# A layer's values projected once per token in six steps and laid into attention blocks by transfers; query and key scales moved into ScalarE's copies; one square and one norm product per unit

## The chip, the cores and the metric

The kernel runs as one program on the eight cores of one Trainium2 chip. Each core has five engines with an instruction stream each: TensorE (PE, matmuls; its weight loads are listed as PEld), VectorE (DVE), ScalarE (ACT), GpSimd (POOL) and SyncE (SP, which here only issues transfers). Streams run in order and wait for one another on semaphores. The metric is the device time of the slowest core in microseconds.

## The reference

The input x has four sequences of 1024 tokens of width 128. The output is x plus two branches, both applied to the normalised x. Branch A is one attention with 16 heads of width 8. Branch B, which the change concerns, is six layers; each is an attention block and a gated feed-forward block with residuals:

```python
for i in range(DEPTH):
    x = attn_layer(shift_tokens(x), Wqkv[i], q_scale[i], k_scale[i], Wo[i]) + x
    x = ffn_layer(shift_tokens(x), ln_g[i], ln_b[i], W1[i], b1[i], W2[i], b2[i]) + x
...
q = l2norm(q) * qs
k = l2norm(k) * ksc
q = q * cos * scale + rotate_half(q) * sin * scale
k = k * cos * inv + rotate_half(k) * sin * inv
out = local_attention(q, k, v)
```

There are 16 heads of width 64. `local_attention` cuts the sequence into windows of 32; a query sees its own window and the 32 tokens before it. `l2norm` divides by the vector's length; `qs` and `ksc` are one factor per channel, and a channel and the one it is rotated with have different factors.

## The kernel before

Each core takes half of one sequence with a halo, 640 tokens, in two **chunks** of 320. Branch A runs first. Branch B then works through 6 layers x 2 chunks x 8 head pairs = 96 **units**. A unit is one pair of heads (128 channels) on one chunk of 320 tokens, in 5 blocks of 64 queries, each against 96 keys.

A software pipeline sets the order. One loop over **slots** is written out for each engine; in slot s the engine does the projection of unit s, the norm of unit s-1, the scores and softmax of unit s-2, the turn of the probabilities and the product with the values of unit s-3, and the output projection of unit s-4. The eight slots of a chunk are called slot 0 to slot 7; the feed-forward steps of a chunk are spread over slots 3 to 7 of the next chunk (`at_ffn`).

A unit's way: PE projects keys into the PSUM bank `pk` and queries into `pq` (L1038, three products, since weights and tokens are split in a high and a low part). ACT copies them to `raw` (L911, L913). The sums of squares need both squared: POOL squares the keys out of `raw` (L703), ACT the queries out of `pq` (L918), PE adds up over a head into `pq` (L1047), ACT takes Ln and Exp (L923, L929) into `rinvc`. SP issues two transfers that swap neighbouring partitions of `raw` into `swp` (L653), and four that spread `rinvc` over the channels into `rinv` (L662). DVE multiplies `raw` and `swp` with the rotation table (L776), POOL adds the two (L707), DVE multiplies by `rinv` once for queries (L785) and once for keys (L786). PE forms the scores (L1056 puts the mask, L1062 the products).

The rotation table holds position and channel factor together. So DVE makes it anew for each layer and chunk, four steps per chunk in slots 0 to 3 of the chunk before (`make_table`, L747).

The values are projected per block: `V_STEPS` lists 5 blocks x 2 halves of the heads, ten steps per chunk. Each step projects the 96 keys of a block, so that the 32 keys two blocks share are projected twice; ACT copies the result into `vals` (L960). `V_SLOTS` = (2, 2, 1, 2, 2, 0, 1, 0) says how many steps a slot has. The first step of a slot goes through `pk` before the sums of squares, the second through `pturn` at the slot's end (L1115).

On DVE the order in a slot is: table step, softmax maximum and subtraction (L792, L796) of unit s-2, first rotation product of unit s, feed-forward steps, norm of unit s-1, softmax sum and reciprocal, second rotation product of unit s. The scores of a slot wait for the norm of the slot before.

## Time and profile before

| | |
|---|---|
| median of the runs shown | 1013.68 us (two runs, 1008.9 and 1018.46) |
| the profiled execution | 1018.71 us, of which the slowest core's span is 1017.1 us |
| spans of the eight cores | 998.2 to 1017.1 us |
| branch A, and what goes before it | 0 to about 283 us |
| the 96 slots of branch B | first projection at 284.9 us, last at 973.6 us |
| the last feed-forward block and the output | to 1017.1 us |
| TensorE's granted clock | 0.94 of full speed over the span |

A slot is 7.2 us long on average. The rows below are from the slowest core. In a timeline row the first number is the start and the second the duration, in us; a bracket at its end gives the idle time of the engine before it and what ended it. The first key projection of a slot (L1038, `pk<-x_high,wqk_high`) serves as the slot's mark.

### The profile page before, as it was taken

The page shows a single profiled execution, that of the slowest core. Times are in us where ns is not written, and L with a number is a line of the kernel's source. Part 1 is how long each engine was busy: PE and PEld are TensorE (multiplying, and loading weights), DVE is VectorE, ACT ScalarE, POOL GpSimd, SP SyncE. Part 2 cuts the span into 40 slices and gives each one's busy share as a digit, 9 for nine tenths or more (in the row PEclk, how much of TensorE's full clock was granted, in tenths as well). Part 3 has the DMA queues.
Part 4 walks back from the last instruction along what each step waited for, and adds up shares of the span by engine and source line. Part 5 has one row for each costly group of instructions (what it writes and reads, how often), then busy time and mean ns, then how long its engine had stood idle before and what let it go on. Part 6 is the DMA issues. An engine that isn't in the chain of part 4 may idle for free.

```text
span 1017.1 us, 25441 instructions; the slowest of 8 cores (998.2 to 1017.1 us)
## 1 busy us (share of the span) xinstructions
PE 830.6 (82%) x7548; PEld 517.4 (51%) x7548; DVE 751.6 (74%) x1145; ACT 595.0 (58%) x1279; POOL 487.5 (48%) x422
## 2 busy tenths in 40 slices
PE   0443888797658899898999998898989998899994
PEld 0300322222236666666666665666666666666662
DVE  6553667673186798879887888878887898877872
ACT  0200554545555577676867677676857777576752
POOL 9000312112156576547665576546665576655540
PEclk9955899989978999999999999999999999999997
DMA  3068000000033444434443344333533344323320
GB/s 85 25 118 170 2 2 1 2 2 1 1 89 111 116 119 142 117 92 118 141 113 111 102 118 142 110 99 105 155 103 112 90 127 128 92 85 93 95 63 14
DMA packets 69660, 89.28 MB, mean 88 GB/s; under 512 B 11272, under 2 KB 52888, under 8 KB 69272
## 3 DMA queue, kind: packets, MB, share of 16 engines
q1 hardware_dynamic: 69528, 87.65, 31.7%
q8 instruction: 67, 1.10, 0.5%
q14 instruction: 65, 0.53, 0.2%
HBM read 23.07 MB, written 1.63 MB: 24 GB/s over the span
## 4 chain that ended last, share of the span: by engine, by line
PE 20%; issue 13%; DVE 13%; POOL 8%; DMA 6%; SPq 6%; ACT 5%; DVEq 1%; ACTq 0%; POOLq 0%
SPq L662 4%; DMA swp<-raw 4%; POOL sq L703 4%; PE pq L1047 3%; PE pscore L1062 3%; DMA rinv<-rinvc 3%; DVE den L802 2%; POOL rot L707 2%; POOL prob L711 2%; PE pk L1038 2%; PE pout L1097 2%; DVE kn L786 2%; DVE rot L776 2%; DVE qn L785 2%; PE pturn L1081 1%
## 5 line engine op out<-in xcount | busy, mean ns | idle before, releaser
L711 POOL TENSOR_TENSOR prob<-prob,rec 128x480 f32<-128x480 f32 x96 | 128.2, 1336 | 236.0 <-DVE rec L804 236.0
L707 POOL TENSOR_TENSOR rot<-rot,swp 128x640 f32<-128x640 f32 x96 | 153.5, 1599 | 32.7 <-DVE swp L776 30.5
L374 ACT ACTIVATE a_work<-a_pS 128x640 f32<-128x640 f32 x128 | 88.4, 704 | 128.9 <-PE a_pS L430 127.2
L264 POOL TENSOR_TENSOR a_diag<-a_work,a_misc 128x128 f32<-128x128 f32 x80 | 36.6, 457 | 196.7 <-ACT a_work L374 193.0
L315 DVE TENSOR_REDUCE a_halfmax<-a_pG 128x1 f32<-128x512 f32 x120 | 79.2, 688 | 51.4 <-PE a_pG L407 50.0
L776 DVE TENSOR_TENSOR rot<-raw,table 128x640 f32<-128x640 f32 x96 | 101.1, 1053 | 19.1 <-ACT raw L913 18.3
L776 DVE TENSOR_TENSOR swp<-swp,table 128x640 f32<-128x640 f32 x96 | 84.6, 881 | 24.9 <-DMA swp<-raw 23.6
L1062 PE MATMUL pscore<-kn,qn 64*64 64x96 f32 x1920 | 101.7, 250 | 0.0
L1047 PE MATMUL pq<-sq,consts 128*64 128x320 f32 x384 | 73.9, 460 | 33.1 <-POOL sq L703 32.9
L1062 PEld LDWEIGHTS pscore<-kn,qn 64*64 64x64 f32 x1920 | 83.2, 134 | 23.8 <-issue 23.8
L703 POOL TENSOR_TENSOR sq<-raw 128x320 f32<-128x320 f32 x96 | 87.6, 912 | 15.8 <-ACT raw L911 15.2
L911 ACT ACTIVATE raw<-pk 128x320 f32<-128x320 f32 x96 | 42.0, 438 | 90.6 <-PE pk L1038 89.4
L923 ACT ACTIVATE lnss<-pq,epsc 128x320 f32<-128x320 f32 x96 | 50.5, 526 | 71.8 <-PE pq L1047 71.1
L1097 PEld LDWEIGHTS pout<-probt,vals 96*64 96x64 f32 x1920 | 71.9, 138 | 30.5 <-issue 20.7
L785 DVE SCALAR_TENSOR_TENSOR qn<-rinv,rot 128x320 f32<-128x320 f32 x96 | 73.5, 766 | 18.5 <-DMA rinv<-rinvc 17.1
L792 DVE TENSOR_REDUCE negm<-pscore 128x5 f32<-128x480 f32 x96 | 62.7, 653 | 20.9 <-PE pscore L1062 19.8
L1097 PE MATMUL pout<-probt,vals 96*64 96x64 f32 x1920 | 75.6, 224 | 1.2 <-ACT probt L944 1.2
L796 DVE TENSOR_TENSOR below<-pscore,negm 128x480 f32<-128x480 f32 x96 | 63.1, 658 | 17.2 <-DVE negm L792 17.0
L430 PE MATMUL a_pS<-a_qstack,a_kstack 128*128 128x320 bf16 x256 | 59.4, 318 | 19.0 <-DMA a_qstack<-m_scr 17.0
L941 ACT ACTIVATE probt<-pturn 96x512 f32<-96x512 f32 x96 | 57.7, 601 | 28.9 <-PE pout L1086 28.7
L1107 PE MATMUL py<-ot,wo 128*128 128x320 f32 x192 | 67.7, 434 | 0.7 <-ACT ot L951 0.7
L1081 PE MATMUL pturn<-consts,prob 128*96 128x128 f32 x384 | 58.8, 276 | 10.2 <-POOL prob L711 8.7
(165 smaller groups left out, 1930.6 us busy)
## 6 DMA issues: line engine op xcount, KB each, us to landing
swp<-raw SPq DMA_DIRECT2D x192, 160.0 KB, 2.2
rinv<-rinvc SPq DMA_DIRECT2D x384, 80.0 KB, 2.1
raw_w<-in_w_qk SPq DMA_DIRECT2D x24, 256.0 KB, 2.9
raw_w<-in_w_v SPq DMA_DIRECT2D x12, 256.0 KB, 3.6
wo<-in_w_oB SPq DMA_DIRECT2D x24, 128.0 KB, 2.4
w<-in_w SPq DMA_DIRECT2D x6, 384.0 KB, 3.4
base<-in_cB SPq DMA_DIRECT2D x1, 1280.0 KB, 24.8
a_kstack<-part_scr SPq DMA_DIRECT2D x6, 192.0 KB
```

The costliest lines, as they stand in the source:

```text
L315: ins = nc.vector.tensor_reduce(halfmax[0:rows, t, c:c + 1], gbank(n)[0:rows, :], axis=AX.X, op=ALU.max, negate=True)
L374: nc.scalar.activation(prob[:, n % NPROB, :].rearrange("p (c n) -> p c n", c=C), chunks((pS0, pS1)[n % 2]), ACT.Exp, scale=SCALE_A).then_i ...
L703: nc.gpsimd.tensor_tensor(sq[:, 1, :], raw[:, u % 2, 1, :], raw[:, u % 2, 1, :], ALU.mult).then_inc(k_squared, 1)
L707: nc.gpsimd.tensor_tensor(rot[:, u % 2, :, :], rot[:, u % 2, :, :], swp[:, u % 2, :, :], ALU.add).then_inc(rotated, 1)
L711: nc.gpsimd.tensor_tensor(prob[:, u % 2, :, :], prob[:, u % 2, :, :], rec[:, u % 2, :].rearrange("p (b o) -> p b o", o=1).broadcast_to([P, ...
L776: nc.vector.tensor_tensor(dst[:, u % 2, :, :], src[:, u % 2, :, :], table[:, which:4:2, cols], ALU.mult).then_inc(done, 1)
L785: nc.vector.scalar_tensor_tensor(qn[:, u % 2, :], rinv[:, u % 2, 0, :], 1e12, rot[:, u % 2, 0, :], ALU.min, ALU.mult)
L1047: last = nc.tensor.matmul(pq[QB * k:QB * (k + 1), 0:CH], headsum, sq[:, k, :], start=True, stop=True, skip_group_check=True)
L1062: last = nc.tensor.matmul(pscore[QB * h:QB * (h + 1), b * KB:(b + 1) * KB], qn[rows, u % 2, b * QB:(b + 1) * QB], kn[rows, u % NP, key:key ...
L1081: last = nc.tensor.transpose(pturn[0:KB, b * P:(b + 1) * P], prob[:, u % 2, b, :], ident)
L1097: last = nc.tensor.matmul(pout[DB * h:DB * (h + 1), b * QB:(b + 1) * QB], vals[:, b, head:head + DB], probt[:, u % 2, b, h * QB:(h + 1) * ...
L1107: nc.tensor.matmul(py[f % 2][:, 0:CH], wo[:, l % 2, p, :], ot[:, u % 2, :], start=(p == 0), stop=(p == NP - 1), skip_group_check=True).the ...
```

## The change

Four edits, all in branch B:

- **Values.** A chunk's 320 tokens are projected once, as three tiles of 128, 128 and 64 tokens and two halves of the heads: six steps instead of ten, `V_SLOTS` = (2, 1, 0, 1, 1, 1, 0, 0). ACT copies them in token order into a new buffer `vnat`. Three transfers per half lay them out as blocks in `vals` (`lay_values`, issued by SP in slots 1 and 5), and in the second chunk of a layer one per half brings the last 32 tokens of the first chunk (`lay_halo`, in slots 0 and 2).
- **Scales.** The factors of queries and keys are given to ACT's copies as a scale per partition. The table is then the same for all layers: `make_table` and its 48 steps go.
- **One square.** `pq` and `pk` become two banks of one tensor `pqk`. ACT squares both in one instruction, between the copy of the keys and the copy of the queries. POOL's square goes. The sums of squares land in `pk`, and are issued before the values' projection, whose first step now goes through `pq`.
- **One norm product.** Queries and keys lie in one tensor `qkn`; DVE multiplies both by `rinv` in one instruction.

```diff
-        V_STEPS = [(b, h) for h in range(2) for b in range(NB)]
-        V_SLOTS = (2, 2, 1, 2, 2, 0, 1, 0)
+        V_STEPS = [(t, h) for h in range(2) for t in range(VT)]
+        V_SLOTS = (2, 1, 0, 1, 1, 1, 0, 0)
...
+            def vals_free(f, h):
+                if f:
+                    sp.wait_ge(valued, NP * (f - 1) + NP // 2 * (h + 1))
+            def lay_halo(f, h):
+                vals_free(f, h)
+                sp.dma_start(vals[0:WIN, 0, HEADS_OF[h]], vnat[VW[-1] - WIN:VW[-1], VT - 1, HEADS_OF[h]]).then_inc(halo_in[h], 16)
+            def lay_values(f, h):
+                sp.wait_ge(v_taken, NV * f + NV // 2 * (h + 1))
+                vals_free(f, h)
+                cols = HEADS_OF[h]
+                sp.dma_start(vals[WIN:KB, 0:NB:2, cols], vnat[0:QB, :, cols]).then_inc(vals_in[h], 16)
+                sp.dma_start(vals[0:WIN, 2:NB:2, cols], vnat[P - WIN:P, 0:VT - 1, cols]).then_inc(vals_in[h], 16)
+                sp.dma_start(vals[0:KB, 1:NB:2, cols], vnat[P - KB:P, 0:VT - 1, cols]).then_inc(vals_in[h], 16)
             for s in range(NU):
+                f, at = s // NP, s % NP
+                if f % C and at in (0, 2):
+                    lay_halo(f, at // 2)
                 swap(s)
                 spread(s)
+                if at in (1, 5):
+                    lay_values(f, at // 4)
...
-                nc.gpsimd.tensor_tensor(sq[:, 1, :], raw[:, u % 2, 1, :], raw[:, u % 2, 1, :], ALU.mult).then_inc(k_squared, 1)
...
-                nc.vector.scalar_tensor_tensor(qn[:, u % 2, :], rinv[:, u % 2, 0, :], 1e12, rot[:, u % 2, 0, :], ALU.min, ALU.mult)
-                nc.vector.scalar_tensor_tensor(kn[:, u % NP, at:at + CH], rinv[:, u % 2, 1, :], 1e12, rot[:, u % 2, 1, :],
+                nc.vector.scalar_tensor_tensor(qkn[:, q:k + 1:k - q, at:at + CH], rinv[:, u % 2, :, :], 1e12, rot[:, u % 2, :, :],
                                                ALU.min, ALU.mult).then_inc(qk_ready, 1)
...
-                if new is not None and NP <= s and s // NP + 1 < NF and s % NP < 4:
-                    make_table(s // NP + 1, s % NP)
...
-                nc.scalar.activation(raw[:, u % 2, 1, :], pk[:, 0:CH], ACT.Copy).then_inc(raw_ready, 1)
+                l = layer(u)
+                nc.scalar.activation(raw[:, u % 2, 1, :], pk[:, 0:CH], ACT.Copy, scale=scales[:, l, 1:2]).then_inc(raw_ready, 1)
                 act.wait_ge(projected, 2 * u + 2)
-                nc.scalar.activation(raw[:, u % 2, 0, :], pq[:, 0:CH], ACT.Copy).then_inc(raw_ready, 1)
...
-                nc.scalar.activation(sq[:, 0, :], pq[:, 0:CH], ACT.Square).then_inc(q_squared, 1)
+                nc.scalar.activation(sq[:, :, :], pqk[:, :, 0:CH], ACT.Square).then_inc(squared, 1)
+                nc.scalar.activation(raw[:, u % 2, 0, :], pq[:, 0:CH], ACT.Copy, scale=scales[:, l, 0:1]).then_inc(raw_ready, 1)
...
-                nc.scalar.activation(vals[:, b, h * half:(h + 1) * half], bank[0:KB, :], ACT.Copy).then_inc(v_taken, 1)
+                nc.scalar.activation(vnat[0:VW[t], t, HEADS_OF[h]], bank[0:VW[t], :], ACT.Copy).then_inc(v_taken, 1)
...
+                if new is not None:
+                    sum_squares(new)
                 if fills > 0:
-                    pe.wait_ge(raw_ready, 2 * s + 1)
-                    project_values(n, pk)
+                    pe.wait_ge(raw_ready, 2 * s + 2)
+                    project_values(n, pq)
                 if (f := at_ffn(s, 5)) is not None:
                     pregate(f, 0)
-                if new is not None:
-                    sum_squares(new)
```

PE's stream, the second half of a slot 1 (unit 33), before:

```order
L1107 MATMUL py<-ot,wo 128x320 [waits ot_ready]
L1115 MATMUL pk<-wv_high,x_high 96x512 [waits raw_ready,w_split]
L1115 MATMUL pk<-wv_high,x_low 96x512
L1115 MATMUL pk<-wv_low,x_high 96x512
L1047 MATMUL pq<-sq,consts 64x320 [waits q_squared,k_squared]
L1047 MATMUL pq<-sq,consts 64x320
L1097 MATMUL pout<-probt,vals 64x64 [waits taken]
L1097 MATMUL pout<-probt,vals 64x64 x9
L1115 MATMUL pturn<-wv_high,x_high 96x512 [waits taken,w_split]
L1115 MATMUL pturn<-wv_high,x_low 96x512
L1115 MATMUL pturn<-wv_low,x_high 96x512
```

The same stretch of the changed kernel (`pqk` holds both banks):

```order
L1117 MATMUL py<-ot,wo 128x320 [waits ot_ready]
L1054 MATMUL pqk<-sq,consts 64x320 [waits squared]
L1054 MATMUL pqk<-sq,consts 64x320
L1125 MATMUL pqk<-wv_high,x_high 64x512 [waits raw_ready,w_split]
L1125 MATMUL pqk<-wv_high,x_low 64x512
L1125 MATMUL pqk<-wv_low,x_high 64x512
L1107 MATMUL pout<-probt,vals 64x64 [waits taken]
L1107 MATMUL pout<-probt,vals 64x64 x9
```

The sums of squares now stand right behind the output projection, with nothing between them and the wait for ACT's square, and the slot's second projection of values is gone.

SP's stream of the changed kernel from slot 1 to slot 2 in the second chunk of the first layer; `vals<-vnat` are the new transfers, the one from 32 partitions alone is the halo:

```order
L660 DMA swp<-raw 64x640 [waits raw_ready,rotated]
L660 DMA swp<-raw 64x640
L669 DMA rinv<-rinvc 64x320 [waits rinvc_ready,qk_ready]
L669 DMA rinv<-rinvc 64x320 x3
L686 DMA vals<-vnat 64x3x512 [waits v_taken,valued]
L687 DMA vals<-vnat 32x2x512
L688 DMA vals<-vnat 96x2x512
L640 DMA wo<-in_w_oB 128x2x128
L679 DMA vals<-vnat 32x512 [waits valued]
L660 DMA swp<-raw 64x640 [waits raw_ready,rotated]
L660 DMA swp<-raw 64x640
```

Four transfers of values stand ahead of slot 2's swap on the one queue, and the last of them waits for `valued`, PE's product with the values in that same slot.

## Rows read from the trace of the kernel before

**Rows 1.** The page, part 1: busy time, share of the span, instructions.

```profile
PE 830.6 (82%) x7548; PEld 517.4 (51%) x7548; DVE 751.6 (74%) x1145; ACT 595.0 (58%) x1279; POOL 487.5 (48%) x422
```

**Rows 2.** The timeline of PE, slots 0, 1 and 2 of a first chunk.

```profile
515.30 0.41 PE L1038 MATMUL pk<-x_high,wqk_high 128*128 128x320 f32 x1
...
517.25 0.61 PE L1081 MATMUL pturn<-consts,prob 128*96 128x128 f32 x4 [0.80 <-POOL prob L711]
...
519.41 0.76 PE L1047 MATMUL pq<-sq,consts 128*64 128x320 f32 x4 [0.20 <-POOL sq L703]
...
520.68 0.47 PE L1115 MATMUL pturn<-wv_high,x_high 128*96 128x512 f32 x1
...
523.47 0.41 PE L1038 MATMUL pk<-x_high,wqk_high 128*128 128x320 f32 x1
...
528.59 0.47 PE L1115 MATMUL pturn<-wv_high,x_high 128*96 128x512 f32 x1
...
529.37 0.38 PE L1056 MATMUL pscore<-mask,identb 128*128 128x480 bf16 x1
...
530.65 0.41 PE L1038 MATMUL pk<-x_high,wqk_high 128*128 128x320 f32 x1
...
531.64 0.60 PE L1081 MATMUL pturn<-consts,prob 128*96 128x128 f32 x4
...
532.18 0.70 PE L1107 MATMUL py<-ot,wo 128*128 128x320 f32 x2
...
533.51 0.76 PE L1047 MATMUL pq<-sq,consts 128*64 128x320 f32 x4
```

**Rows 3.** The timeline of PE: starts of slots 3 to 7, and of the next two chunks.

```profile
536.45 0.41 PE L1038 MATMUL pk<-x_high,wqk_high 128*128 128x320 f32 x1
...
544.66 0.41 PE L1038 MATMUL pk<-x_high,wqk_high 128*128 128x320 f32 x1
...
551.74 0.41 PE L1038 MATMUL pk<-x_high,wqk_high 128*128 128x320 f32 x1
...
558.42 0.41 PE L1038 MATMUL pk<-x_high,wqk_high 128*128 128x320 f32 x1
...
565.80 0.41 PE L1038 MATMUL pk<-x_high,wqk_high 128*128 128x320 f32 x1
...
572.39 0.42 PE L1038 MATMUL pk<-x_high,wqk_high 128*128 128x320 f32 x1
...
630.91 0.41 PE L1038 MATMUL pk<-x_high,wqk_high 128*128 128x320 f32 x1
```

**Rows 4.** The timeline of ACT in slot 2 of that chunk.

```profile
531.62 0.44 ACT L911 ACTIVATE raw<-pk 128x320 f32<-128x320 f32 x1 [1.18 <-PE pk L1038]
```

**Rows 5.** The timeline of DVE in the same slot.

```profile
532.63 1.04 DVE L776 TENSOR_TENSOR rot<-raw,table 128x640 f32<-128x640 f32 x1 [0.30 <-ACT raw L913]
...
534.29 0.48 DVE L786 SCALAR_TENSOR_TENSOR kn<-rinv,rot 128x320 f32<-128x320 f32 x1
```

**Rows 6.** The page, part 5: busy us, mean ns; idle before, and releaser.

```profile
L374 ACT ACTIVATE a_work<-a_pS 128x640 f32<-128x640 f32 x128 | 88.4, 704 | 128.9 <-PE a_pS L430 127.2
...
L1047 PE MATMUL pq<-sq,consts 128*64 128x320 f32 x384 | 73.9, 460 | 33.1 <-POOL sq L703 32.9
...
L911 ACT ACTIVATE raw<-pk 128x320 f32<-128x320 f32 x96 | 42.0, 438 | 90.6 <-PE pk L1038 89.4
L923 ACT ACTIVATE lnss<-pq,epsc 128x320 f32<-128x320 f32 x96 | 50.5, 526 | 71.8 <-PE pq L1047 71.1
...
L785 DVE SCALAR_TENSOR_TENSOR qn<-rinv,rot 128x320 f32<-128x320 f32 x96 | 73.5, 766 | 18.5 <-DMA rinv<-rinvc 17.1
```

**Rows 7.** The groups by line, from 140 us on: the table steps.

```profile
L747 DVE TENSOR_SCALAR table<-base,scales 128x320 f32<-128x320 f32 x48 | 42.5, 895 | 0.0
```

**Rows 8.** The page, part 6 (KB each, median us to landing): the swap.

```profile
swp<-raw SPq DMA_DIRECT2D x192, 160.0 KB, 2.2
```

**Rows 9.** The chain that ended last: one swap behind three weight loads.

```profile
727.17 4.13 DMA swp<-raw
```

More of the change, by code:

```diff
@@ L48 @@
 TURN = BANK // P
+VT = -(-CH // P)
+VW = [min(P, CH - t * P) for t in range(VT)]
 NF = L * C
@@ L88, in first_buffers @@
     sb = lambda n, s: ctx.enter_context(nc.sbuf_tensor(n, s, F32))
-    shapes = {"base": [P, 4, W], "consts": [P, CONSTS], "scales": [P, L, 4], "par": [P, L, PAR], "raw_w": [P, RING, SPLIT],
+    shapes = {"table": [P, 4, W], "consts": [P, CONSTS], "scales": [P, L, 2], "par": [P, L, PAR], "raw_w": [P, RING, SPLIT],
               "wo": [P, 2, NP, D], "w1": [P, 2, 2 * DIP], "w2": [P, 2, NJ, D], "wo_a": [P, NG, D], "y": [P, W]}
     first = {n: sb(n, s) for n, s in shapes.items()}
-    for n in ("const_in", "base_in", "wo_in", "ffw_in", "last_in"):
+    for n in ("const_in", "table_in", "wo_in", "ffw_in", "last_in"):
         first[n] = ctx.enter_context(nc.semaphore(n))
@@ L102, in load_first @@
     sp.dma_start(first["par"][:, :, :], a["par"]).then_inc(first["const_in"], 16)
-    sp.dma_start(first["base"][:, :, :], a["cB"]).then_inc(first["base_in"], 16)
+    sp.dma_start(first["table"][:, :, :], a["cB"]).then_inc(first["table_in"], 16)
     for k in range(RING):
@@ L524, in branch_b @@
         sem = lambda n: ctx.enter_context(nc.semaphore(n))
-        table = sb("table", [P, 4, W])
-        base, consts, scales, par, raw_w, wo, w1, w2, wo_a, y = (first[n] for n in (
-            "base", "consts", "scales", "par", "raw_w", "wo", "w1", "w2", "wo_a", "y"))
+        table, consts, scales, par, raw_w, wo, w1, w2, wo_a, y = (first[n] for n in (
+            "table", "consts", "scales", "par", "raw_w", "wo", "w1", "w2", "wo_a", "y"))
         ident, mean_w = (consts[:, i * P:(i + 1) * P] for i in range(2))
@@ L572, in branch_b @@
         v_filled, v_taken = sem("v_filled"), sem("v_taken")
+        vals_in, halo_in = ([sem(f"{what}_in{h}") for h in range(2)] for what in ("vals", "halo"))
         xa_ready, xb_ready = sem("xa_ready"), sem("xb_ready")
@@ L582, in branch_b @@
         LAST_SLOT = NU + 8
-        V_STEPS = [(b, h) for h in range(2) for b in range(NB)]
-        V_SLOTS = (2, 2, 1, 2, 2, 0, 1, 0)
+        V_STEPS = [(t, h) for h in range(2) for t in range(VT)]
+        V_SLOTS = (2, 1, 0, 1, 1, 1, 0, 0)
         NV = len(V_STEPS)
+        HEADS_OF = [slice(h * NP * P // 2, (h + 1) * NP * P // 2) for h in range(2)]
         SPLIT_SLOTS = (1, 2, 3, 5, 6, 7)
@@ L718, in _ @@
                     add_rotated(older)
-                if new is not None:
-                    square_k(new)
                 for k in splits_of(s - 1) if s else ():
@@ L757, in _ @@
                 split_tokens(c)
-                for k in range(4):
-                    make_table(c, k)
             nc.vector.tensor_copy(identb[:, :], ident)
@@ L953, in take_values @@
             def take_values(n, bank):
-                u, (b, h) = n // NV * NP, V_STEPS[n % NV]
-                half = NP * P // 2
+                f, (t, h) = n // NV, V_STEPS[n % NV]
                 act.wait_ge(v_filled, n + 1)
-                if u:
-                    act.wait_ge(valued, u - NP // 2 if h == 0 else u)
-                nc.scalar.activation(vals[:, b, h * half:(h + 1) * half], bank[0:KB, :], ACT.Copy).then_inc(v_taken, 1)
+                if f:
+                    act.wait_ge(vals_in[h], 48 * f)
+                if f % C and t == VT - 1:
+                    act.wait_ge(halo_in[h], 16 * (f // C + 1))
+                nc.scalar.activation(vnat[0:VW[t], t, HEADS_OF[h]], bank[0:VW[t], :], ACT.Copy).then_inc(v_taken, 1)
             def square(f):
@@ L992, in _ @@
                     take_qk(new)
-                if new is not None:
-                    square_q(new)
                 if ending is not None:
@@ L1032, in project_qk @@
                     pe.wait_ge(ln_done, u)
-                    n, fills = v_steps(u - 1)
-                    pe.wait_ge(v_taken, n + min(fills, 1))
                 for k, dst in ((1, pk), (0, pq)):
+                    if u and k == 0:
+                        n, fills = v_steps(u - 1)
+                        pe.wait_ge(v_taken, n + min(fills, 1))
                     for n, (wn, xn) in enumerate(PRODUCTS):
@@ L1062, in score @@
                         last = nc.tensor.matmul(pscore[QB * h:QB * (h + 1), b * KB:(b + 1) * KB],
-                                                qn[rows, u % 2, b * QB:(b + 1) * QB], kn[rows, u % NP, key:key + KB],
+                                                qkn[rows, q_slot(u), WIN + key:WIN + key + QB], qkn[rows, k_slot(u), key:key + KB],
                                                 start=False, stop=True, skip_group_check=True)
@@ L1293, in lay_out @@
     cols = lambda s: np.pad(s, ((0, 0), (0, DIP - DI))).reshape(L, NJ, P).transpose(0, 2, 1)
[L1294 removed]
+    scales = c(np.concatenate([two(qs), two(ks)], 2).transpose(1, 0, 2))
     par = c(np.concatenate([np.asarray(i["L0_ffn_ln_g"])[:, :, None], np.asarray(i["L0_ffn_ln_b"])[:, :, None],
```

54 lines of the change are left out of this document (23 added, 31 removed).

## Prediction

> **What bounds the kernel now.** The shares of busy time come first [rows 1]: PE 82%, DVE 74%. Neither is full, so the time lies in how the engines wait for one another. Branch B has one rhythm, the slot, so the timeline of PE comes next, with the first key projection of each slot as the mark [rows 2, 3]. A first chunk takes 572.39 - 515.30 = 57.1 us, a second one 630.91 - 572.39 = 58.5. The first chunk's slots, 0 to 7, take 8.17, 7.18, 5.80, 8.21, 7.08, 6.68, 7.38 and 6.59 us. The reader is to see that they differ by 2.4 us and why.
>
> PE's own work in a slot, from start to start [rows 2]: scores and projection 529.37 to 531.64, 2.27 us; turn 0.54; output projection and one step of values 1.33, of which the step is 529.37 - 528.59 = 0.78; sums of squares and product with the values 520.68 - 519.41 = 1.27. That is 4.6 us and 0.78 for each step of values, with feed-forward products on top. Slots 4 and 5 show no wait beyond such work, so they are PE's. In slots 0 and 1 PE waits: 0.80 for POOL's probabilities, then for POOL's square. That square ended 32.9 us of PE's idle time over all units [rows 6]. In slot 2 a ring decides: scores, softmax subtraction, rotation product, norm, next scores. The key copy starts 531.62 - 530.65 = 0.97 after the mark [rows 4], the rotation product at 1.98, the norm ends at 534.77 [rows 5], and the next mark comes 536.45 - 534.77 = 1.68 later.
>
> **What the change does, part by part.**
>
> POOL's square and the table steps. Both lie on the path of some slots, none of others. The 48 table steps take 895 ns each [rows 7], in slots 0 to 3, before the softmax of the slot. In slot 0 DVE comes late out of slot 7, so the step delays scores; elsewhere DVE has room. POOL's square goes from slots 0, 1 and 3.
>
> The one square. A copy takes 438 ns; Ln, with a per-partition operand, takes 526 on the same shape [rows 6]. I take +88 ns for each scaled copy (bounds 0 and +88). For the square of 2 x 320 columns I take the 704 ns of an exponential on 640 columns out of PSUM [rows 6]; two squares at a copy's 438 would be the upper bound, 876. Copies overlap their successor by 0.10. So the key copy starts at 0.97, the square at 1.40, the query copy at 2.00 and ends at 2.53. The rotation product waits for it and starts some 0.24 later, as now, at 2.77: **0.79 later** than today's 1.98. The swap starts as much later; it lands in 2.2 us [rows 8], at about 5.5, when DVE gets there.
>
> PE's order. PE is free for the sums of squares at 0.99 + 0.54 + 0.55 = 2.08. The square ends at 2.10 and reaches PE at about 2.3. So each slot gains a new wait of 0.2 us on PE, where a step of values lay before; it is longer where the key copy is late (slots 5 and 6). Ln doesn't come sooner: ACT has the turned probabilities and an exponential ahead of it. Hence `rinv` arrives as today.
>
> Steps of values. Ten steps become six: one less in slots 1 to 4 and 6, one more in slot 5. Whatever its rows, a step streams 512 columns, so each stays at 0.78.
>
> The norm. Two products, 766 ns and 480 [rows 5, 6], become one of 640 columns. The nearest row is the rotation product of 640 columns, 1.04 [rows 5]; the lower bound is the sum of two short ones less one start, about 0.82. I take 0.9.
>
> Laying out. Per half 384 + 128 + 384 KB, 24 times, and 12 halos of 64 KB. The nearest row is a swap behind 832 KB of weight loads, which lands in 4.13 us instead of 2.2 [rows 8, 9], so 1.9 late. A swap that lands by 6.3 costs nothing, since the next rotation product waits until 2.77 anyway: the softmax may start 0.8 late. I count the lays at nothing, with this wait as cover. The halo is different: in slot 2 of a second chunk SP waits for PE's product with the values, until about 4.2, ahead of the swap. The swap lands near 7.5, the next softmax starts 2 us late, 0.8 is covered, and slot 3 is 1.0 longer.
>
> The slots then. A ring slot is 2.77 + a rotation product + a norm + 1.68: with 0.82 and 0.82 it is 6.1, with 1.04 and 1.04 it is 6.5; I take 6.3.
> - Slot 0: PE's 4.6 + 2 x 0.78 + 0.2, and most of its wait for POOL's probabilities (0.80): 7.2 for 8.17.
> - Slot 1: the ring, 6.3 for 7.18. Slot 2: the ring, 6.3 for 5.80, as the rotation product comes later.
> - Slot 3: the ring with two residual adds, about 1.0: 7.2 for 8.21.
> - Slot 4: PE, 7.08 - 0.78 + 0.2 = 6.5. Slot 5: PE, 6.68 + 0.78 + 0.2 = 7.7.
> - Slot 6: a step less, but the wait for a late square: 7.3 for 7.38. Slot 7: the ring with two residual adds, 7.1 for 6.59.
>
> The sum is 55.6 for 57.1. A second chunk takes 1.0 more in slot 3, and I give it 0.2 for the first chunk's better case in slot 5: 56.4 for 58.5. On average -1.8, twelve times: -21.6. The very first chunk waits longer than the rest for the tables and for a weight split ahead of the sums of squares; I give that -3. The profiled execution took 1018.7 us; what lies outside the slots stays. 1018.7 - 24.6 = 994.1. That execution is 5.0 above the median of 1013.7, so the forecast is **989 us** as a median.
>
> **The rivals.**
> - *POOL out of the way* (0.17). Without its square POOL disturbs DVE less: two-input products fall to 0.82, slot 0 loses its wait. For it: the first norm product takes 766 on average, the second, of the same shape, 480 undisturbed. Against it: the addition and the division stay on POOL. Slots 1, 2, 3 and 7 lose 0.2 each, slot 0 loses 0.5: -1.3 per chunk, 973 us.
> - *The ring is the bound, and disturbed* (0.23). The query copy comes 0.79 later in every slot. If rotation product and norm keep the disturbed lengths (1.04 and the two norms' 766 + 480 = 1.25), and the softmax starts late on top, ring slots take 6.8. Four slots by 0.5 is +2.0 per chunk, +24: 1013 us, no change. It decides wherever DVE's way round is longer than PE's 4.6 + 0.2 + steps.
> - *The lays hold the swap* (0.10). Behind 896 KB each of 24 swaps lands 1.9 late, and three more issues precede it on SP. If the cover of 0.8 is already used, because softmax starts late in slots 3 and 6, each costs its 1.9: 24 x 1.9 = 46, so 989 + 46 = 1035 us, slower than before. It decides once swaps in slots 2 and 6 land later than 6.3 after the mark. For it stands the row of 4.13; against it, that slot 6 has its norm late anyway. The Trainium skill (SBUF — State Buffer, Door 1: The DMA port swizzle) says that partitions 0 to 63 reach only half of the ports, 196 GB/s at 1 MiB against 328 for all 128. By an estimate from that page the first transfer of a lay, out of 64 adjacent partitions, would take 2.0 us instead of 1.2, and 24 x 0.8 = 19 us would come on top of the forecast: 1008 us. No row here has such a shape.
> - *The square is not one square's price.* At 876 ns it delays the query copy by 0.17 in ring slots, 4 x 0.17 x 12 = 8 us: 997, inside the forecast's own spread.
>
> **How the numbers follow.** The forecast has 0.50, with a spread of 977 to 1001 from the ring's 6.1 to 6.5. Two per cent of 1013.7 is 20 us, about what a measurement of this kernel can tell, so the line lies at 993.4; of the forecast about 0.38 is below it. Faster: 0.38 + 0.17 = 0.55. Within 2%: 0.12 + 0.23 = 0.35. Slower: 0.10. The range leaves out half of the fastest case and most of the slowest: 968 to 1016.
>
> **What would show it.** Right: PE's wait for POOL's square gone, and one for ACT's square of about 0.2 in its place; the rotation product at about 2.8 after the mark; slots 0, 1 and 3 shorter by about 1, slot 5 longer by about 1, slot 2 of a second chunk with a swap that starts after PE's product with the values. Wrong: swaps of slots 2 and 6 that land after 6.3 with DVE idle before the second rotation product; slots 1 and 2 at 6.8 or more; or all slots near PE's own work.

## The result and the profile after

The changed kernel takes **1093.35 us** (median of 11 runs, 1082.52 to 1107.61) where the kernel before takes 1016.56 on the same chip (10 runs). The ratio is 1.0765, interval 1.0719 to 1.0812: slower by 7.7%, where 989 us had been forecast, with 968 to 1016 as the range. The profiled execution took 1097.59 us, its span is 1096.0. Where some executions of an experiment had one die at a lower clock than the other, the medians given below leave them out.

The page of the changed kernel: part 1, one row of part 2, and the rows of parts 5 and 6 that answer to [rows 1, 5, 6, 8].

```profile
PE 853.2 (78%) x7404; PEld 520.3 (47%) x7404; DVE 679.9 (62%) x1001; ACT 614.4 (56%) x1231; POOL 375.6 (34%) x327
...
PEclk9855999999688889988899999889988989999997
...
L790 DVE TENSOR_TENSOR swp<-swp,table 128x640 f32<-128x640 f32 x96 | 90.2, 940 | 133.9 <-DMA swp<-raw 133.8
...
L922 ACT ACTIVATE raw<-pqk,scales 128x320 f32<-128x320 f32 x96 | 50.5, 526 | 111.5 <-PE pqk L1046 111.5
...
L799 DVE SCALAR_TENSOR_TENSOR qkn<-rinv,rot 128x640 f32<-128x640 f32 x96 | 86.1, 896 | 11.0 <-DMA rinv<-rinvc 10.0
...
L1054 PE MATMUL pqk<-sq,consts 128*64 128x320 f32 x384 | 74.5, 463 | 15.2 <-ACT sq L926 14.5
...
swp<-raw SPq DMA_DIRECT2D x192, 160.0 KB, 2.5
...
vals<-vnat SPq DMA_DIRECT2D x48, 384.0 KB, 4.8
...
vals<-vnat SPq DMA_DIRECT2D x24, 128.0 KB, 4.0
```

Every engine is busy for a smaller share than in [rows 1]. DVE and POOL have less work, but PE, with four steps of values fewer in a chunk, is busy for 853.2 us instead of 830.6 and still idles longer. PE's 32.9 us of waiting for POOL's square [rows 6] are gone, and 14.5 for ACT's square have come, as forecast. New is DVE's wait for the swap: 133.8 us, where the kernel before had 23.6.

The slots say where. The table has the mean distance of PE's slot marks, in us, over the third to the eleventh chunk. Beside before, forecast and after stand three experiments, which are told below: e2 (values projected in ten steps as before, the rest changed), e15 (e2 with the lays as mere traffic) and e5 (the change with its lays issued elsewhere).

| slot | before | forecast | after | e2 | e15 | e5 |
|---|---|---|---|---|---|---|
| first chunks: 0 | 8.16 | 7.2 | 7.11 | 7.48 | 6.94 | 7.51 |
| 1 | 7.18 | 6.3 | 6.32 | 6.61 | 6.68 | 5.81 |
| 2 | 6.19 | 6.3 | 6.69 | 5.86 | 6.14 | 6.86 |
| **3** | 8.10 | 7.2 | **11.24** | 7.10 | **11.22** | 7.34 |
| 4 | 7.08 | 6.5 | 6.70 | 7.16 | 7.66 | 6.38 |
| 5 | 6.82 | 7.7 | 8.76 | 6.81 | 6.74 | 7.99 |
| 6 | 7.71 | 7.3 | 6.99 | 7.36 | 7.36 | 6.98 |
| **7** | 6.60 | 7.1 | **10.12** | 7.02 | **10.30** | 7.29 |
| sum | 57.8 | 55.6 | 63.9 | 55.4 | 63.0 | 56.2 |
| second chunks: 2 | 6.70 | 6.3 | 7.53 | 6.32 | 6.33 | 7.53 |
| **3** | 7.70 | 8.2 | **10.42** | 7.32 | **10.88** | 7.77 |
| 5 | 7.30 | 7.5 | 8.06 | 7.12 | 7.11 | 8.54 |
| **7** | 6.63 | 7.1 | **11.51** | 7.34 | **11.83** | 7.70 |
| sum of all eight | 58.2 | 56.4 | 65.1 | 57.6 | 65.3 | 59.1 |

After minus forecast is 8.3 us in a first chunk and 8.7 in a second, 102 us over twelve; 1093 - 989 is 104. Slots 3 and 7 make 7.1 and 6.6 of it. They are the slots behind the two lays of a chunk.

The chain of the changed kernel that ended last, slots 1 to 3 of a first chunk (marks at 678.61, 684.71 and 690.80), in order of time: start, duration, what.

```profile
685.47 0.59 SPq L669
...
686.21 0.66 SPq L686
...
686.91 0.64 SPq L687
...
687.60 1.35 SPq L688
...
689.06 0.53 SPq L645
...
689.75 1.19 SPq L660
...
690.99 4.96 DMA swp<-raw
...
696.04 0.06 DVE swp L790
...
696.78 0.66 DVE negm L805
...
697.61 0.67 DVE below L809
...
699.15 0.47 DVE xb L824
...
700.28 1.41 PE py L1131 x2
```

After the spread SP issues the three transfers of a lay (L686 to L688) and a weight load, 3.4 us in all. So the swap of slot 2 (L660) is issued 689.75 - 684.71 = 5.04 after its mark; without lays it is 2.58. Then 4.96 pass until it has landed, where [rows 8] have 2.2 from the issue on. DVE gets it 11.33 after the mark. DVE's stream runs in order, so the softmax of slot 3 (L805, L809) and the residual add (L824), on which PE waits, stand behind it.

What PE makes of that: its timeline in slot 3 of the same chunk (start, duration, operation; the bracket is the idle time before and its releaser), and its granted clock by half microseconds (stretch; its length, PE busy; PEclk, DMA share, GB/s).

```profile
689.54 0.36 PE L1063 MATMUL pscore<-mask,identb 128*128 128x480 bf16 x1 [0.51 <-DVE qkn L799]
689.83 1.04 PE L1069 MATMUL pscore<-qkn 64*64 64x96 f32 x20
690.80 0.41 PE L1046 MATMUL pqk<-x_high,wqk_high 128*128 128x320 f32 x1
...
694.57 0.80 PE L1107 MATMUL pout<-probt,vals 96*64 96x64 f32 x20
700.28 1.41 PE L1131 MATMUL py<-xb,consts 128*128 128x320 f32 x2 [4.90 <-DVE xb L824]
701.48 0.61 PE L1063 MATMUL pscore<-mask,identb 128*128 128x480 bf16 x1
702.01 1.86 PE L1069 MATMUL pscore<-qkn 64*64 64x96 f32 x20
703.81 0.63 PE L1046 MATMUL pqk<-x_high,wqk_high 128*128 128x320 f32 x1
```

```profile
695.50:696.00 0.50, 0.00 (x0) 1.00 0.53 133
697.50:698.00 0.50, 0.00 (x0) 0.70 0.78 307
698.00:698.50 0.50, 0.00 (x0) 0.50 0.06 21
704.00:704.50 0.50, 0.50 (x2) 0.50 0.01 3
704.50:705.00 0.50, 0.50 (x5) 0.98 0.00 0
```

The late swap costs twice. PE idles 4.90 us, and in that time the granted clock falls from full (2.4 GHz) to half (1.2 GHz); it comes back only at 704.5. So the score products take 1.86 instead of 1.04 and the mask 0.61 instead of 0.36. From 285 to 960 us, most of the slots, the granted clock is 0.91, in the kernel before 0.99. In slot 7 it is the same with the feed-forward: PE waits for `hid`, which DVE makes behind the late swap of slot 6.

### The profile page after: what moved, and what is told of

The parts are those of the page before. It is cut to its first block, busy times and chain, and to the rows that moved or that the text cites. A ratio compares the mean times of both kernels' runs of the same rounds, so it can differ in the third digit from the quotient of the medians.

```text
span 1096.0 us, 24333 instructions; the slowest of 8 cores (1070.7 to 1096.0 us)
## 1 busy us (share of the span) xinstructions
PE 853.2 (78%) x7404; PEld 520.3 (47%) x7404; DVE 679.9 (62%) x1001; ACT 614.4 (56%) x1231; POOL 375.6 (34%) x327
## 4 chain that ended last, share of the span: by engine, by line
PE 26%; SPq 14%; DMA 10%; issue 9%; DVE 6%; ACT 6%; POOL 1%; DVEq 0%; ACTq 0%; POOLq 0%
DMA swp<-raw 10%; SPq L669 5%; PE pqk L1046 4%; PE pscore L1069 4%; SPq L688 3%; PE px L1161 3%; PE pturn L1088 2%; PE pqk L1125 2%; PE pqk L1054 2%; SPq L660 2%; PE pout L1107 2%; PE py L1117 2%; DVE hid L840 1%; SPq L686 1%; SPq L687 1%
## 5 line engine op out<-in xcount | busy, mean ns | idle before, releaser
L737 POOL TENSOR_TENSOR prob<-prob,rec 128x480 f32<-128x480 f32 x96 | 110.0, 1146 | 332.9 <-DVE rec L817 332.9
L790 DVE TENSOR_TENSOR swp<-swp,table 128x640 f32<-128x640 f32 x96 | 90.2, 940 | 133.9 <-DMA swp<-raw 133.8
L790 DVE TENSOR_TENSOR rot<-raw,table 128x640 f32<-128x640 f32 x96 | 93.0, 969 | 55.8 <-ACT raw L927 55.7
L922 ACT ACTIVATE raw<-pqk,scales 128x320 f32<-128x320 f32 x96 | 50.5, 526 | 111.5 <-PE pqk L1046 111.5
L1069 PE MATMUL pscore<-qkn 64*64 64x96 f32 x1920 | 109.9, 263 | 0.0
L1069 PEld LDWEIGHTS pscore<-qkn 64*64 64x64 f32 x1920 | 90.3, 143 | 23.9 <-issue 23.9
L799 DVE SCALAR_TENSOR_TENSOR qkn<-rinv,rot 128x640 f32<-128x640 f32 x96 | 86.1, 896 | 11.0 <-DMA rinv<-rinvc 10.0
L1107 PEld LDWEIGHTS pout<-probt,vals 96*64 96x64 f32 x1920 | 65.8, 138 | 45.0 <-issue 43.8
L1054 PE MATMUL pqk<-sq,consts 128*64 128x320 f32 x384 | 74.5, 463 | 15.2 <-ACT sq L926 14.5
L1046 PE MATMUL pqk<-x_high,wqk_high 128*128 128x320 f32 x192 | 74.9, 390 | 9.5 <-POOL wqk_low L726 9.5
L944 ACT ACTIVATE prob<-below 128x480 f32<-128x480 f32 x96 | 58.4, 608 | 34.1 <-DVE below L809 33.8
L805 DVE TENSOR_REDUCE negm<-pscore 128x5 f32<-128x480 f32 x96 | 62.7, 653 | 21.1 <-PE pscore L1069 20.8
L809 DVE TENSOR_TENSOR below<-pscore,negm 128x480 f32<-128x480 f32 x96 | 63.1, 658 | 17.2 <-DVE negm L805 17.1
```

The costliest lines, as they stand in the source:

```text
L737: nc.gpsimd.tensor_tensor(prob[:, u % 2, :, :], prob[:, u % 2, :, :], rec[:, u % 2, :].rearrange("p (b o) -> p b o", o=1).broadcast_to([P, ...
L790: nc.vector.tensor_tensor(dst[:, u % 2, :, :], src[:, u % 2, :, :], table[:, which:4:2, cols], ALU.mult).then_inc(done, 1)
L799: nc.vector.scalar_tensor_tensor(qkn[:, q:k + 1:k - q, at:at + CH], rinv[:, u % 2, :, :], 1e12, rot[:, u % 2, :, :], ALU.min, ALU.mult).th ...
L1046: last = nc.tensor.matmul(dst[:, 0:CH], wqk[wn][:, u % NP, k * P:(k + 1) * P], xs[xn][:, f % 2, WIN:WIN + CH], start=(n == 0), stop=(n == ...
L1054: last = nc.tensor.matmul(pk[QB * k:QB * (k + 1), 0:CH], headsum, sq[:, k, :], start=True, stop=True, skip_group_check=True)
L1069: last = nc.tensor.matmul(pscore[QB * h:QB * (h + 1), b * KB:(b + 1) * KB], qkn[rows, q_slot(u), WIN + key:WIN + key + QB], qkn[rows, k_sl ...
```

## The experiments

**Theory Q**: the lays hold the swaps of slots 2 and 6. **Rival R**: the later query copy and the new place of the sums of squares make the loss, and the swap is late because everything is.

### Leaving the lays out, and undoing the values

e1_no_lays keeps the lays of the first chunk only, and no halos; from the second chunk on `vals` holds old data.

```diff
-                if at in (1, 5):
+                if f == 0 and at in (1, 5):
```

> The changed kernel without the transfers that lay the values out, from the second chunk on (the first chunk's blocks are used again, so this leaves out 22 of 24 lays and all halos, and the values are those of chunk one). Theory Q (the lays hold the swap of slots 2 and 6, and with it DVE, ACT and PE in the slot behind): slots 3 and 7, which take 10.4 to 11.5 us in the changed kernel, fall to about 7.2; 22 x 3.8 = 84 us less than 1093, so about 1000 (985 to 1015). Rival R (the query copy that comes 0.8 later and the new place of the sums of squares cost the time): nothing of that changes here, so above 1070.

Measured 1011.55 us, ratio 0.9956 (0.9904 to 1.0007). Q holds, R falls: without the lays the loss of 77 us is gone. But it is not the 989 that the rest of the forecast promised.

e2_old_values projects the values per block in ten steps, straight into `vals`, with the old `V_SLOTS`; scales, square and norm stay changed.

```diff
-        V_STEPS = [(t, h) for h in range(2) for t in range(VT)]
-        V_SLOTS = (2, 1, 0, 1, 1, 1, 0, 0)
+        V_STEPS = [(b, h) for h in range(2) for b in range(NB)]
+        V_SLOTS = (2, 2, 1, 2, 2, 0, 1, 0)
```

> The changed kernel with the values projected per block in ten steps as before, no new transfers; the scales in the copies, the one square, the one norm product and the new place of the sums of squares stay. Theory Q: four steps of 0.78 us per chunk come back on PE, of which slot 4 shows 0.8 and slot 5 gives 0.8 back; about the same as without the lays, 1000 (985 to 1015), so slightly faster than before. Rival R: still 1060 or more.

Measured 999.21 us (three runs, 994.94 to 1004.56), ratio 0.9836 (0.975 to 0.9923). Three of the four edits gain 1.6%. Six steps instead of ten, even with no lay after the first chunk, seem to lose some of that again (e1, 1011.55; the two intervals just overlap).

### Only the lays

e15_only_lays puts the 24 lays into e2 as traffic: same shapes and places, from the constant table into a tensor that nothing reads.

```diff
+                sp.dma_start(spare[WIN:KB, 0:NB:2, :], table[0:QB, 0:VT, 0:BANK]).then_inc(spare_in, 16)
+                sp.dma_start(spare[0:WIN, 2:NB:2, :], table[P - WIN:P, 0:VT - 1, 0:BANK]).then_inc(spare_in, 16)
+                sp.dma_start(spare[0:KB, 1:NB:2, :], table[P - KB:P, 0:VT - 1, 0:BANK]).then_inc(spare_in, 16)
```

> The kernel of e2_old_values (values projected per block in ten steps and copied straight into the blocks) with the 24 lays as traffic alone: SP issues the same three transfers of 384, 128 and 384 KB at the same places, from the constant table into a tensor that nothing reads, and nobody waits for them but the next lay. Theory Q with K: a swap held behind the lays is enough, whatever the projection does; slots 3 and 7 take 10 to 11 us as in the changed kernel, the granted clock over the layers falls to about 0.91, and the median is about 1080 us (1060 to 1092). Rival: the lays hurt only together with the six-step projection (its waits for landed values, its emptier slots); then 1000 to 1015 us.

Measured 1089.23 us, ratio 1.0688 (1.0607 to 1.0768). e2 and e15 ran on two chips, so their ratios are compared: the traffic alone costs 1.0688 - 0.9836 = 0.085 of some 1017 us, 87 us, 3.6 for each lay (the medians as they are differ by 90). Slots 3 and 7 are as long as after the change (table). So the cause is shown by taking it away and by adding it alone. The granted clock from 285 to 960 us is 0.94, against 1.00 in e2; it did not fall to the 0.91 that had been expected. The waits from 300 to 960 us, of e15 and then of e2 (engine, line, releaser: us in total, times, longest):

```profile
DVE swp L779 <- DMA swp<-raw: 109.9, 53, 6.2
...
PE px L1147 <- DVE hid L829: 27.9, 9, 4.7
PE py L1117 <- DVE xb L813: 22.3, 9, 3.5
```

```profile
DVE swp L765 <- DMA swp<-raw: 30.7, 48, 4.0
...
PE px L1133 <- DVE hid L815: 0.3, 1, 0.3
```

When a swap is issued and when its second half lands, mean us after the slot's mark:

| | slot 2, first chunks | slot 2, second | slot 6, first | slot 6, second |
|---|---|---|---|---|
| e2 | 2.58, 5.42 | 2.58, 5.88 | 2.58, 5.49 | 3.10, 5.74 |
| e15 | 4.37, 9.65 | 4.94, 9.76 | 3.45, 8.49 | 5.09, 10.08 |
| after | 4.97, 10.32 | 7.25, 10.90 | 3.50, 7.91 | 3.98, 9.00 |
| e5 | 2.83, 6.01 | 2.87, 5.94 | 2.58, 5.70 | 2.77, 5.41 |

In e15 the swap of slot 2 is 4.2 late: 1.8 because SP issues three transfers first, and 2.4 between issue and landing, where the transfers ahead of it are still under way. (In the chain above, the last transfer of the lay lands at 692.79, the two halves of the swap at 693.61 and 695.95.) Nobody in e15 waits for the data of the lays but the next lay.

### Queue or engines

e4_act_queue has ScalarE issue the same lays, at the end of its slots 1 and 5, so that no lay stands ahead of the swap on SP's queue.

```diff
-                sp.dma_start(vals[WIN:KB, 0:NB:2, cols], vnat[0:QB, :, cols]).then_inc(vals_in[h], 16)
+                nc.scalar.dma_start(vals[WIN:KB, 0:NB:2, cols], vnat[0:QB, :, cols]).then_inc(vals_in[h], 16)
```

> The changed kernel with the same lays and halos, issued by ScalarE at the end of the same slots instead of SyncE. If the place in SP's queue is what holds the swap: swaps land 5.3 to 6 us after the mark again and slots 3 and 7 fall to 7 to 8; ScalarE pays about 3 x 0.6 us of issue in slots 1 and 5; about 1010 (995 to 1030). If it is the sixteen shared DMA engines, whatever the queue: swaps of slots 2 and 6 still land after 8 and the time stays above 1070.

Measured 1092.82 us, ratio 1.0775 (1.0681 to 1.0868). The total would say that nothing changed; the trace says that another loss took its place. Slots 3 and 7 are down to 7.0 to 8.0, and the swaps of slots 2 and 6 land 3.0 to 3.5 after their issue, where e15 has 4.8 to 5.3. But they are issued late, at 4.75 to 5.56 after the mark, so they still land at 8.0 to 8.6. Transfers issued from 621 to 628 us (engine, operation, count, KB each, median us to landing), and ACT's timeline there:

```profile
vals<-vnat ACTq DMA_DIRECT2D x2, 384.0 KB, 4.8
rinv<-rinvc SPq DMA_DIRECT2D x4, 80.0 KB, 4.0
```

```profile
621.17 0.67 ACTq L962 DMA_DIRECT2D vals<-vnat  x1
...
621.87 2.30 ACTq L963 DMA_DIRECT2D vals<-vnat  x1
624.20 0.88 ACTq L964 DMA_DIRECT2D vals<-vnat  x1
625.24 0.63 ACT L886 ACTIVATE wqk_high<-raw_w 128x512 fp32r<-128x512 f32 x1 [3.52 <-issue]
625.78 0.51 ACT L898 ACTIVATE raw<-pqk,scales 128x320 f32<-128x320 f32 x1
```

The spread, on SP's queue, lands in 4.0 us beside lays on ACT's queue, 2.1 otherwise: the DMA engines are shared, and another queue does not keep a transfer out of the way. The Trainium skill (DMA: Bandwidth & Descriptors, section "Issuing engines are not separate DMA queues") says that transfers started by different engines run on the same 16 DMA engines and interleave; this row agrees. Secondly ACT spends 3.9 us on issuing, and its key copy of slots 2 and 6 comes 2.3 to 3.9 after the mark instead of 0.9 to 1.4. DVE meets both in the slot that follows: its first rotation product waits for ACT's copy, and then its norm for the spread.

```profile
627.47 0.83 DVE L766 TENSOR_TENSOR rot<-raw,table 128x640 f32<-128x640 f32 x1 [2.84 <-ACT raw L903]
629.92 0.82 DVE L775 SCALAR_TENSOR_TENSOR qkn<-rinv,rot 128x640 f32<-128x640 f32 x1 [1.63 <-DMA rinv<-rinvc]
```

That is why slots 2 and 6, not 3 and 7, are long here (10.5 to 11.0). In the slot shown the spread is the last to come; how the loss divides between the two was not tested.

### Another place in SP's order

e5_between splits each lay and issues it between swap and spread: one transfer of 384 KB in slots 1 and 5, the rest one slot later, the second halo in slot 3.

```diff
                 swap(s)
+                if at in (1, 5):
+                    lay_pairs(f, at // 4)
+                if at in (2, 6):
+                    lay_rest(f, at // 4)
                 spread(s)
```

> The changed kernel with the lays moved on SP's queue: the 384 KB out of tiles 0 and 1 behind the swap of slots 1 and 5, the other two transfers behind the swap of slots 2 and 6, both ahead of the spread of the inverse norms; the second halo in slot 3. Theory Q: the swap of slots 2 and 6 has only 384 KB of an earlier slot ahead of it and lands by 6.5, but the spread of slots 2 and 6 is late by 1.5 to 2 us; slots 3 and 7 at 7.5 to 9, about 1040 (1010 to 1060). If the bytes alone count: above 1070.

Measured 1013.11 us, ratio 0.9978 (0.9929 to 1.0027). All the bytes are moved, and the loss is gone: swaps land at 5.4 to 6.0 after the mark. What decides is which transfer the lays stand in front of. The spread, now behind part of a lay, lands up to 1.3 later than in e2 (slot 2 of second chunks, 10.47 after the mark for 9.17), but `rinv` is needed only in the next slot.

e6_no_halos leaves out the halos and the waits for them; the first block of a second chunk reads old values.

```diff
-                if f % C and at in (0, 2):
-                    lay_halo(f, at // 2)
```

> The changed kernel without its twelve halo transfers and the waits for them (the second chunk's first block then reads older values). The forecast gave their wait on SP 1.0 us in slot 3 of each second chunk, 6 us in all: 1087 us. If the lays alone hold the swap and the halo's wait lies under that, nothing: 1093 us. If the halo's wait is the larger part in second chunks, slot 2 and slot 3 there lose 2 to 3 us together: 1075 to 1080 us.

One run: 1094.68 us. In this run the halo costs nothing to be seen beyond the lays: slot 3 of second chunks takes 10.57 without it, 10.42 with it.

### Wait or clock

e8_filled gives PE products that nothing reads in its two long waits, five ahead of the mean in slot 3 and two ahead of the last feed-forward product in slot 7.

```diff
+                    for _ in range(times):
+                        nc.tensor.matmul(bank[:, 0:CH], mean_w, table[:, 0, 0:CH], start=True, stop=True, skip_group_check=True)
```

> The changed kernel with work that nothing reads put into PE's two long waits: five products of 128x320 into px ahead of the mean in slot 3, two into pout ahead of the feed-forward's last product in slot 7 (0.70 us each at full clock). Theory K: the late swap costs twice, once as a wait and once because the granted clock falls to half in the wait, so that what comes after it takes double (residual mean 1.41 us, score products 1.86 us, six down products 3.00 us). Then slot 3 falls from 11.2 and 10.4 to about 9.2 and 8.8, slot 7 from 10.1 and 11.5 to about 9, the granted clock over the layers rises from 0.91 to 0.97 or more, and the median is about 1055 us (1040 to 1068). Rival W: the loss is the wait alone, the low clock lies beside waiting; then nothing is gained, 1085 to 1105 us.

Measured 1072.78 us, ratio 1.0553 (1.0467 to 1.0639): 20 us better than the change by doing more work. The granted clock from 285 to 960 us rises from 0.91 to 0.96 (row below: stretch; PE busy; PEclk, DMA share, GB/s).

```profile
285.00:960.00 675.00, 601.45 (x5443) 0.96 0.49 136
```

Neither expectation is met: the clock is part of the loss, but less of it than I said. The filling was too short in second chunks, where slot 7 still idles 2.6 us and slot 3 has not become shorter (11.13). So 20 us of 77 is what the clock costs at least. A second reading puts it higher: from e2 to e15, PE's busy time in slots 3, 4 and 7, for the same instructions, grows by 3.4 us in a first chunk and 3.1 in a second, its idle time there by 4.5 and 5.2. By that some four tenths of the loss is the clock; the exact split stays open.

### Why six steps gain nothing

e10_steps is e5 with the step of slot 5 moved to the empty slot 2.

```diff
-        V_SLOTS = (2, 1, 0, 1, 1, 1, 0, 0)
+        V_SLOTS = (2, 1, 1, 1, 1, 0, 0, 0)
```

> The kernel of e5_between with one step of values moved from slot 5 to slot 2 (V_SLOTS = 2, 1, 1, 1, 1, 0, 0, 0; the value weights of the second half are split one place earlier for it). Theory E: without the held swap the six-step projection gains nothing because slot 2 has no step: PE idles there 1.5 to 2.3 us a slot, the granted clock falls into slot 3, while slot 5 is PE-bound with its step (8.0 to 8.5 us). Then slot 5 falls to about 7.2, slot 3 to about 7.0, slot 2 stays at 6.9 to 7.5, and the median is about 997 us (986 to 1004). Rival: the ring of scores, softmax, rotation and norm sets all these slots; then 1010 to 1018 us as e5_between.

Measured 1012.06 us, ratio 0.997 (0.993 to 1.0011): my theory falls, and the time is the one that the rival gave. Slot 5 still takes 8.15 and 7.93 though its step is gone. The waits from 300 to 960 us of e10 and then of e2:

```profile
PE pscore L1070 <- DVE qkn L806: 28.8, 29, 2.7
...
PE pqk L1061 <- ACT sq L933: 16.2, 21, 2.2
```

```profile
PE pscore L1038 <- DVE qkn L774: 14.1, 22, 1.5
...
PE pqk L1029 <- ACT sq L901: 5.6, 16, 1.0
```

Where PE has less to do it waits longer: for the norm in slot 2 (0.8 us in first chunks and 1.7 in second ones in e10, against 0 and 0.5), for ACT's square in slot 5 (1.1 and 1.2, against 0.1 and 0.4). In e2 PE idles 34.5 us over all slots, in e10 68.0. The ten steps of e2 fill time in which PE would wait. Slots 1 and 2 of first chunks show it best: with three, one and two steps in them they take 12.5 us together in e2, 12.7 in e5 and 12.6 in e10, which is the forecast's two ring slots of 6.3. A step taken out of slot 1 comes back as a wait in slot 2. In slot 5 it is ACT's order: in one slot 5 of e10 (mark at 614.42) ACT loads an activation table from 612.74 on (1.28 us), then does a copy, a weight split and three gates, and comes to the key copy, which the square follows, only at 616.12. On average that copy starts 2.1 to 2.2 after the mark there; in e2, whose slot 4 is 0.6 to 0.7 longer, 1.0 to 1.4.

### Which of the other edits gains

e11_table_steps puts DVE's table steps (40 of them) back into e2, written where nothing reads them.

```diff
+                    nc.vector.tensor_scalar(spare[:, s % NP, :], table[:, s % NP, f % C * CH:(f % C + 1) * CH], scales[:, f // C, 0:1], None, ALU.mult)
```

> The kernel of e2_old_values (values projected per block as before, the three other edits kept) with DVE's 44 table steps put back ahead of the softmax in slots 0 to 3, written to a tensor that nothing reads. The forecast had them on the path in slot 0 alone: slot 0 about 0.7 longer, 8 us in all, 1010 us. If DVE has room everywhere: 1002 us. If they are on the path in all four slots: 0.9 x 44, about 1040 us.

One run: 1003.96 us, 5 over e2's median and within e2's runs (994.94 to 1004.56). Slots 0 to 3 are 0.5 longer together in first chunks and 0.3 in second ones; slot 0 alone takes 7.64 and 7.50 instead of 7.48 and 7.49. The 40 steps are some 36 us of DVE's time at 895 ns each [rows 7], so DVE had room for nearly all of it; a loss of a few us can't be told from one run.

e12_pool_square undoes the one square in e2. The keys squared carry their factor here, so the norm of the keys is another.

```diff
+                nc.gpsimd.tensor_tensor(sq[:, 1, :], raw[:, u % 2, 1, :], raw[:, u % 2, 1, :], ALU.mult).then_inc(k_squared, 1)
```

> The kernel of e2_old_values with the one square undone: POOL squares the keys, ACT the queries after both copies, and PE's sums of squares wait for both, as before the change (the keys squared carry their factor, so the norm of the keys is not the reference's). The forecast took POOL's square out of the path of slots 0, 1 and 3; if that is where e2_old_values gains its 1.6 per cent, this one loses it: 1012 to 1020 us, with a wait for POOL's square of about 1 us in slots 1 and 3. If the single norm product gives the gain: 1000 to 1006 us.

Measured 1055.23 us, ratio 1.0364 (1.0328 to 1.0401): some 55 us over e2, far more than the 10 to 18 expected, and slower than the kernel before, which has POOL's square too. The wait in e12:

```profile
PE pqk L1040 <- POOL sq L711: 65.1, 84, 2.2
```

It was 32.9 us before [rows 6]. The kernel before issues a step of values ahead of the sums of squares, which covers part of POOL's square; in e12 the sums come first. So the one square and the new order belong together, and with that order the square is what gains. What it would gain in the old order, and what the one norm product gains, no run here takes apart.

e13_square_last has the square behind both copies in all slots, e16_late_in_two in slots 2 and 7 alone.

```diff
+                late = u % NP in (2, 7)
+                if late:
+                    nc.scalar.activation(raw[:, u % 2, 0, :], pq[:, 0:CH], ACT.Copy, scale=scales[:, l, 0:1]).then_inc(raw_ready, 1)
```

> The kernel of e2_old_values with the one square after both copies instead of between them, in all slots. The query copy then ends 0.6 us sooner and with it the rotation product, but PE gets the sums of squares 0.45 us later. If the ring of scores, softmax, rotation and norm sets most slots: 0.5 less in each, about 985 us. If PE sets slots 1, 3, 4, 5 and 6, as e2_old_values's missing idle time there says: 0.45 more in those five and 0.6 less in slot 7, about 12 to 15 us more, 1014 us.

Two runs, 1003.9 and 1017.5 us: no verdict. The slots say that PE's side was right: slots 1, 3, 4, 5 and 6 of first chunks are 0.4 to 0.7 longer than in e2, slot 7 is 0.4 shorter.

> The kernel of e2_old_values with the square after both copies only in slots 2 and 7, where PE waits for the norm product at the slot's end (0.6 and 0.7 us in slot 7, 0.5 in slot 2 of second chunks). If the ring sets those slots: 0.5 less in slot 7 and 0.2 less in slot 2 on average, about 993 us (988 to 998). If the norm waits for rinv there and not for the rotation product: no change, 1002 us.

Measured 996.80 us (995.08 to 998.33), ratio 0.9777 (0.9753 to 0.98), the fastest here and faster than both kernels. Slot 7 of first chunks falls from 7.02 to 6.77, slot 2 does not fall (6.17 for 5.86): there PE now waits 0.4 for the square. The median is 2.4 us below e2's, and the intervals overlap, so no gain of this edit over e2 is shown.

## Why the prediction was wrong

**The step that failed** is "I count the lays at nothing, with this wait as cover". The rule behind it, that a swap which lands by 6.3 is free, holds as far as the runs go: in slots 2 and 6, swaps at 5.4 to 6.0 cost nothing (e5), and swaps at 7.9 to 10.9 make the next slot 10 to 11.5 us long; nothing in between was tested. It is no rule for every slot: in slot 5 of second chunks of e5 the swap lands at 8.5, and slot 6 takes 7.3, as slot 5 itself is 8.5 long. The landing was not worked out for the lays. Three things were left out of it. SP issues the lay first, so the swap of slot 2 in first chunks starts 1.8 (e15) to 2.4 later. It then runs beside 896 KB on the DMA engines and lands another 2.4 later, at 10.3 where 5.5 was written. And DVE keeps its order, so the next slot's softmax, residual and `hid` are late with it.

**The rival that came true** is the third, lays that hold the swap, with a chance of 0.10. Place, mechanism and the deciding point (6.3 after the mark) were as told, and what was to show it wrong, DVE idle before the second rotation product, is the 133.8 us row. Its price of 1.9 per lay was too small: measured are 3.6 (e15) to 3.7 (1093.35 - 1011.55 over the 22 lays that e1 leaves out). The row of 4.13 [rows 9] is a landing alone; it holds neither the late issue nor what the wait then does to the granted clock, with which the prediction did not reckon at all. The range ended at 1016, between the second rival's 1013 and this one's 1035, so it left out the only case on the slow side.

**The first lay transfer.** It lands in 4.0 us (24 issues of L686, median 4.04), not the estimates' 1.2 or 2.0. The Trainium skill (SBUF — State Buffer, Door 1: The DMA port swizzle) has partitions 0 to 63 reach only half of the ports. In e5 the transfer of the same 384 KB out of partitions 32 to 127, which reach both halves, lands in 3.9. No penalty of the 64 partitions is to be seen between these two rows, though they stand in different company on the queue. Neither estimate came near: both divide the bytes by a rate for 1 MiB, and in e5 a halo of 64 KB alone took 2.0 us.

**The halo** was given 6 us (its own terms, 2 us late with 0.8 covered, make 1.2 a chunk and not 1.0, so 7) and in e6 costs nothing to be seen. With it the swap of slot 2 in second chunks is issued 1.4 later (at 7.25 after the mark, without it 5.81), but lands only 0.4 later (10.90 for 10.46): the lay had made it late already.

**The square** came out as worked out. One slot 1 of the changed kernel (mark at 678.61), ACT and then DVE:

```profile
679.52 0.53 ACT L922 ACTIVATE raw<-pqk,scales 128x320 f32<-128x320 f32 x1 [1.28 <-PE pqk L1046]
679.95 0.70 ACT L926 ACTIVATE sq<-pqk 128x640 f32<-128x640 f32 x1
680.53 0.53 ACT L927 ACTIVATE raw<-pqk,scales 128x320 f32<-128x320 f32 x1
```

```profile
681.24 0.83 DVE L790 TENSOR_TENSOR rot<-raw,table 128x640 f32<-128x640 f32 x1 [0.95 <-ACT raw L927]
```

The key copy starts at 0.91 after the mark (0.97 forecast), the square at 1.34 (1.40) and lasts 0.70 (0.704), the query copy ends at 2.45 (2.53), the rotation product starts at 2.63 (2.77). The scaled copy takes 526 ns, +88 as taken. PE's new wait for the square is 14.5 us over 96 units, 0.15 each (0.2 forecast). The norm takes 896 ns (0.9 forecast) and the rotation products 969 and 940, so the 0.82 of the first rival did not come.

**The table steps** were on the path of slot 0 by the forecast; in e11 they make it 0.0 to 0.2 longer.

**The steps of values.** By the forecast slot 4 is PE's and loses a step, which it does (6.70 and, with the lays out of the way in e5, 6.38; forecast 6.5). But slots 4 and 5 together do not become shorter: 13.9 before, 14.2 forecast, 14.4 in e5, and in second chunks 14.4 before, 15.4 in e5. I added PE's instructions per slot and took the second chunk for a copy of the first with a halo. In a second chunk ACT and POOL split the next weights too, and slots 2, 5 and 7 wait for norm and square: 59.1 us in e5 against 56.4. Six chunks by 2.7 and six by 0.6 make 20 us, most of what lies between 989 and 1013. So with the lays gone or moved the change stands at 1012 to 1013. The second rival had put it at 1013, but that is mostly chance: it took four ring slots at 6.8 with a rotation product of 1.04 and norms of 1.25. In e5's first chunks slots 1 and 2 take 12.7 together (12.6 by the forecast, 13.6 by that rival) and slots 3 and 7 take 7.3 each (7.2 and 7.1 by the forecast, 7.7 and 7.6 by the rival); the one norm of the changed kernel takes 0.90, not 1.25. Only some slots of second chunks are as long as it said (slot 2 with 7.5, slot 7 with 7.7). In slot 5 it is ACT's late square. The forecast named that wait for slots 5 and 6, but gave slot 5 only the 0.2 of every slot.

## What to carry to other kernels

A new transfer is costed by what stands behind it: list the queue's order, add the issue times of the new transfers to the start of the next short one, take the landing of bytes in flight on top, and follow the late arrival through the in-order engine that waits for it. Put bulk behind the short transfer that somebody waits for, not ahead of it; giving it to another engine's queue keeps neither the DMA engines nor that engine's time free. Work taken off TensorE gains nothing where it was filling a wait, and a longer wait can bring the granted clock down for what follows.
